# Context padded by the host and all opening loads on SyncE; cross keys stored once per part, loaded in two row groups

## What was changed

The host pads the context to 13 times 128 rows and lays it out by partition. SyncE issues all opening loads, in a new order; the modulation weights are a load apart from those of q, k and v. In VectorE's order the first statistics come ahead of the modulation, and one split of k goes to GpSimd. The stack is ordered by product and then by head dimension, where it was the other way round. In DRAM the keys are stored in four slots, parts 0, 1, 0 and 2, where there were six rows; the loads take slots 0 to 3 as 32 rows and slots 0 and 1 again as 16 rows, for all heads. In layer 0 the first three chunks are loaded ahead of the last chunk's store. Changed counts of waits are left out.

```diff
-PAIRS = ((0, 0), (0, 1), (0, 2), (1, 0), (1, 1), (2, 0))
-RUNS = ((0, 3), (3, 5), (5, 6))
+PAIRS = ((0, 0), (0, 1), (1, 0), (0, 2), (2, 0), (1, 1))
+SLOTS = (0, 1, 0, 2)
...
-        self.kc_dram = dram("kc_dram", (2, NH // 2, 2, STACK, S), BF16)
+        self.kc_dram = dram("kc_dram", (2, NH // 2, 2, len(SLOTS), HD, S), BF16)
...
 def store_k(sp, rows, cols, parts, signal):
 
-    dst = part_rows(rows, cols)
-    for j0, j1 in RUNS:
-        sp.dma_start(dst[:, j0:j1, :], parts[:, 0:j1 - j0, :]).then_inc(signal.sem, 16)
+    for slot, part in enumerate(SLOTS):
+        sp.dma_start(rows[:, :, slot, :, cols].rearrange("h f d c -> (h f) d c"), parts[:, part, :]).then_inc(signal.sem, 16)
...
 class Opening, sp:
-        first, last = W_OFF[0][0]["so"], W_OFF[0][0]["co"]
+        qkv, rest, late = W_OFF[0][0]["q"], W_OFF[0][0]["so"], W_OFF[0][0]["co"]
         sp.dma_start(p.x[:], p.io["x"]).then_inc(s["x_in"].sem, 16)
         sp.dma_start(p.const[:], p.io["const"]).then_inc(s["x_in"].sem, 16)
-        sp.dma_start(p.w[:, 0, 0:first, :], p.io["w0"][:, 0:first, :]).then_inc(s["mod_in"].sem, 16)
-        sp.dma_start(p.w[:, 0, first:last, :], p.io["w0"][:, first:last, :]).then_inc(s["w_in"].sem, 16)
+        sp.dma_start(p.cond[:], p.io["cond"]).then_inc(s["cond_in"].sem, 16)
+        sp.dma_start(p.w[:, 0, 0:qkv, :], p.io["w0"][:, 0:qkv, :]).then_inc(s["mod_in"].sem, 16)
+        sp.dma_start(p.vec[:, 0, 0:V_OFF[0][1]], p.io["v0"]).then_inc(s["mod_in"].sem, 16)
+        for (j0, j1), here in zip(self.CTX[0:2], self.arrived[0:2]):
+            sp.dma_start(self.raw[:, 0, j0:j1, :], p.io["ctx"][:, j0:j1, :]).then_inc(here.sem, 16)
+        sp.dma_start(p.w[:, 0, qkv:rest, :], p.io["w0"][:, qkv:rest, :]).then_inc(s["qkv_in"].sem, 16)
+        for (j0, j1), here in zip(self.CTX[2:], self.arrived[2:]):
+            sp.dma_start(self.raw[:, 0, j0:j1, :], p.io["ctx"][:, j0:j1, :]).then_inc(here.sem, 16)
+        sp.dma_start(p.w[:, 0, rest:late, :], p.io["w0"][:, rest:late, :]).then_inc(s["w_in"].sem, 16)
         sp.dma_start(p.place[:], p.io["place"]).then_inc(s["placed"].sem, 16)
...
 class Opening, act:
-        act.dma_start(p.cond[:], p.io["cond"]).then_inc(s["mod_in"].sem, 16)
-        act.dma_start(p.vec[:, 0, 0:V_OFF[0][1]], p.io["v0"]).then_inc(s["mod_in"].sem, 16)
-        for (j0, j1), here in zip(self.CTX[:-1], self.arrived):
-            act.dma_start(self.raw[:, 0, j0:j1, :], p.io["ctx"][0, j0 * P:j1 * P, :].rearrange("(j p) d -> p j d", p=P)).then_inc(here.sem, 16)
-        full = (CT - 1) * P
-        act.wait_ge(s["zeros"].sem, s["zeros"].at(1))
-        act.dma_start(self.raw[0:S - full, 0, CT - 1, :], p.io["ctx"][0, full:S, :]).then_inc(self.arrived[-1].sem, 16)
         nc.scalar.preload_act_table_set(SILU)
-        act.wait_ge(s["mod_in"].sem, s["mod_in"].at(48))
+        act.wait_ge(s["cond_in"].sem, s["cond_in"].at(16))
         nc.scalar.activation(p.cact[:], p.cond[:], ACT.Silu).then_inc(s["cact"].sem, 1)
...
 class Opening, dve:
+        statistics(0)
         n_mod, at, to = dict(L_WEIGHTS[0])["mod"], V_OFF[0][0]["mod"], p.modv[:, 0]
...
         last.then_inc(s["mod"].sem, 1)
-        statistics(0)
         statistics(1)
...
-        self.split(dve, nc.vector, s["qsplit"], 8, "k", 1)
...
 class Opening, pool:
-        nc.gpsimd.memset(self.raw[:, 0, CT - 1, :], 0.0).then_inc(s["zeros"].sem, 1)
...
         self.split(pool, nc.gpsimd, s["ksplit"], 0, "k", 0)
+        self.split(pool, nc.gpsimd, s["ksplit"], 4, "k", 1)
...
     def load_keys(self, sp, cols):
-        k_st = self.p.k_flat[:].rearrange("p (t h c) -> p t h c", t=NG, h=2)
-        for t in range(NG):
+        k_st = self.p.k_flat[:].rearrange("p (h c) -> p h c", c=S)
+        for j0, j1 in ((0, len(SLOTS)), (len(SLOTS), GROUPS)):
             for hf in range(2):
-                rows = slice(HALF * hf + STACK_AT, HALF * hf + STACK_AT + STACK)
-                sp.dma_start(k_st[rows, t, :, cols], self.p.kc_dram[self.layer % 2, 2 * t:2 * t + 2, hf, :, cols].rearrange("h r c -> r h c")).then_inc(self.s["loaded"].sem, 16)
+                rows = slice(HALF * hf + STACK_AT + HD * j0, HALF * hf + STACK_AT + HD * j1)
+                sp.dma_start(k_st[rows, :, cols], self.p.kc_dram[self.layer % 2, :, hf, 0:j1 - j0, :, cols].rearrange("h i d c -> (i d) h c")).then_inc(self.s["loaded"].sem, 16)
...
 def stage_self, sync, layer 0:
                 for c, (c0, w) in enumerate(C_CHUNKS):
+                    if c == 3:
+                        sp.wait_ge(g["kst0"].sem, g["kst0"].at(128))
+                        sp.wait_ge(g["kst1"].sem, g["kst1"].at(64))
+                        onward.load_keys(sp, slice(0, C_CHUNKS[3][0]))
                     sp.wait_ge(g[f"kp{c % 2}"].sem, g[f"kp{c % 2}"].at(c // 2 + 1))
                     store_k(sp, p.kc_dram[0], slice(c0, c0 + w), k3[:, c, :, 0:w], g[f"kst{c % 2}"])
                 for k in range(2):
-                    sp.wait_ge(g[f"kst{k}"].sem, g[f"kst{k}"].at(96))
-                onward.load_keys(sp, slice(0, S))
+                    sp.wait_ge(g[f"kst{k}"].sem, g[f"kst{k}"].at(128))
+                onward.load_keys(sp, slice(C_CHUNKS[3][0], S))
...
 def own:
-    return {"x": x.reshape(TOK, D).T, "cond": cond.T, "ctx": ctx, "ctxT": ctx.transpose(0, 2, 1)}
+    rows = np.zeros((CT * P, D), np.float32)
+    rows[0:S] = ctx[0]
+    return {"x": x.reshape(TOK, D).T, "cond": cond.T, "ctx": rows.reshape(CT, P, D).transpose(1, 0, 2), "ctxT": ctx.transpose(0, 2, 1)}
```

More of the change, by code:

```diff
@@ L155, in sig @@
         return self.signals[name]
-def part_rows(rows, cols):
-    return rows[:, :, :, cols].rearrange("h f (d j) c -> (h f d) j c", j=GROUPS)
 def store_k(sp, rows, cols, parts, signal):
-    dst = part_rows(rows, cols)
-    for j0, j1 in RUNS:
-        sp.dma_start(dst[:, j0:j1, :], parts[:, 0:j1 - j0, :]).then_inc(signal.sem, 16)
+    for slot, part in enumerate(SLOTS):
+        sp.dma_start(rows[:, :, slot, :, cols].rearrange("h f d c -> (h f) d c"), parts[:, part, :]).then_inc(signal.sem, 16)
 def keep_warm(p, bank, n):
@@ L205, in __init__ @@
         self.p, self.raw, self.normed, self.vs, self.kf = p, raw, normed, vs, kf
-        names = ("zeros", "x_in", "mod_in", "w_in", "placed", "rest_in", "cact", "mean", "xc", "sq", "var", "ln", "rstd", "xn", "h", "mod_mm", "mod_add", "mod",
+        names = ("zeros", "x_in", "cond_in", "mod_in", "qkv_in", "w_in", "placed", "rest_in", "cact", "mod_mm", "mod_add", "mod",
                  "proj", "out", "qsplit", "ksplit", "eps", "stats", "aggr", "cln", "crstd", "norm", "turned", "copied", "kproj", "kout")
         self.s = {n: p.sig("og_" + n) for n in names}
+        self.shared = ("mean", "xc", "sq", "var", "ln", "rstd", "xn", "h")
+        self.s.update({n: p.sig("n_" + n) for n in self.shared})
         self.arrived = [p.sig(f"og_ctx{k}") for k in range(len(self.CTX))]
@@ L239, in sp @@
         sp.dma_start(p.id_bf[:], p.io["id_bf"]).then_inc(s["placed"].sem, 16)
-        sp.dma_start(p.w[:, 0, last:W_OFF[0][1], :], p.io["w0"][:, last:W_OFF[0][1], :]).then_inc(s["rest_in"].sem, 16)
+        sp.dma_start(p.w[:, 0, late:W_OFF[0][1], :], p.io["w0"][:, late:W_OFF[0][1], :]).then_inc(s["rest_in"].sem, 16)
         sp.dma_start(p.sel[:], p.io["sel"]).then_inc(s["rest_in"].sem, 16)
@@ L252, in pe @@
             nc.tensor.matmul(self.stat[:, c, 0:CH], p.const[:, C_MEAN, :], self.f[:, c, :], start=True, stop=True).then_inc(s["var"].sem, 1)
-        pe.wait_ge(s["mod_in"].sem, s["mod_in"].at(48))
+        pe.wait_ge(s["mod_in"].sem, s["mod_in"].at(32))
         pe.wait_ge(s["cact"].sem, s["cact"].at(1))
@@ L258, in pe @@
         last.then_inc(s["mod_mm"].sem, 1)
+        pe.wait_ge(s["qkv_in"].sem, s["qkv_in"].at(16))
         for c in range(NC):
@@ L304, in act @@
             nc.scalar.activation(self.f[:, c, :], self.h[:, c, :], ACT.Square).then_inc(s["sq"].sem, 1)
+        act.wait_ge(s["mod_in"].sem, s["mod_in"].at(32))
         for c in range(NC):
@@ L319, in act @@
                 if c == 0:
-                    act.wait_ge(s["zeros"].sem, s["zeros"].at(3))
+                    act.wait_ge(s["zeros"].sem, s["zeros"].at(2))
                 ins = nc.scalar.activation(self.vs[:, 0, c:c + 1, :, 0:HD], src.rearrange("p (k h d) -> p k h d", k=1, d=HD), ACT.Copy)
@@ L357, in statistics @@
             dve.wait_ge(self.arrived[q].sem, self.arrived[q].at(16))
-            if q == len(self.CTX) - 1:
-                dve.wait_ge(s["zeros"].sem, s["zeros"].at(1))
             for j in range(*self.CTX[q]):
@@ L384, in dve @@
             nc.vector.tensor_tensor(self.h[:, c, :], self.h[:, c, :], self.rstd[:, c, :], ALU.mult).then_inc(s["xn"].sem, 1)
+        statistics(0)
         n_mod, at, to = dict(L_WEIGHTS[0])["mod"], V_OFF[0][0]["mod"], p.modv[:, 0]
-        dve.wait_ge(s["mod_in"].sem, s["mod_in"].at(48))
+        dve.wait_ge(s["mod_in"].sem, s["mod_in"].at(32))
         dve.wait_ge(s["mod_mm"].sem, s["mod_mm"].at(1))
@@ L419, in pool, with done @@
```

(17 more changed lines are left out.)

## What the kernel has to compute

```python
x_norm = modulate(_ln(x), shift_a, scale_a)          # layer 0
q, k, v = jnp.split(x_norm @ W_qkv + b_qkv, 3, axis=-1)
x = x + gate_a[:, None] * (attention(q, k, v) @ W_proj + b_proj)   # 16 heads of 8
q_c = _ln(x) @ W_qc + b_qc
k_c, v_c = jnp.split(_ln(context) @ W_kvc + b_kvc, 2, axis=-1)
x = x + softmax(q_c @ k_c.T * hd ** -0.5) @ v_c @ W_cproj + b_cproj   # 1601 keys
x = x + gate_m[:, None] * mlp(modulate(_ln(x), shift_m, scale_m))
x = layer1(x, cond, context)   # the same stages, with rotary positions
x = layer2(x, cond, context)   # cross-attention over the 16 largest scores
x = layer3(x, ...)             # cross-attention, router and experts
```

## The kernel as it stood

| | before |
|---|---|
| median of 3 runs | 735.03 us (734.36 to 749.0) |
| profiled execution, its own time | 735.65 us |
| its span, slowest core | 733.9 us |
| PE / DVE / ACT / POOL busy | 78% / 68% / 58% / 14% |
| granted TensorE clock, mean of that core | 0.903 |
| opening; self-attention of layer 0 | 0 to 33.1 us; 33.1 to 82.4 us |
| DMA to landing, key stores and loads | 2.8 / 7.4 / 14.9 us (least, median, most) |

### Its profile

The page is one execution under the profiler, slowest core; times in us unless marked ns, Lnnn a source line. Parts: engine busy times, 40 slices in busy tenths (PEclk is TensorE's granted clock), DMA queues, the critical chain, the costliest instruction groups (busy, mean ns, idle before and its releaser), DMA issues. The chain is left out here.

```text
span 733.9 us, 16138 instructions; the slowest of 8 cores (723.2 to 733.9 us)
## 1 busy us (share of the span) xinstructions
PE 569.8 (78%) x6632; PEld 347.2 (47%) x6656; DVE 502.6 (68%) x841; ACT 427.7 (58%) x777; POOL 105.0 (14%) x305
## 2 busy tenths in 40 slices
PE   4588489999897888999899863387577757588996
PEld 3345234565654534655654521245354434355665
DVE  2572386776257387687246459999999995898154
ACT  3254237768534427778544454687768677676444
POOL 5062003451013000420002000000000000000010
PEclk9999889999999999999998985588967888888999
DMA  8148910241019010530026040000000000000000
GB/s 243 64 105 79 187 83 2 36 69 36 15 25 230 3 46 2 77 62 3 2 38 98 2 189 0 1 1 1 1 1 1 1 1 1 2 1 2 2 0 8
DMA packets 18235, 31.58 MB, mean 43 GB/s; under 512 B 2348, under 2 KB 14194, under 8 KB 17522
## 3 DMA queue, kind: packets, MB, share of 16 engines
q1 hardware_dynamic: 16212, 29.71, 18.8%
q10 hardware_dynamic: 1950, 0.83, 0.5%
HBM read 23.03 MB, written 7.51 MB: 42 GB/s over the span
## 5 line engine op out<-in xcount | busy, mean ns | idle before, releaser
L1842 DVE TENSOR_REDUCE mpart<-ring 128x1 f32<-128x400 f32 (+1 forms) x256 | 130.2, 568 | 37.1 <-PE ring L1570 36.1
L1750 ACT ACTIVATE prob<-x_ps 128x1024 f32<-128x1024 f32 (+1 forms) x112 | 102.7, 965 | 9.2 <-PE x_ps L1649 8.5
L2595 ACT ACTIVATE prob<-xa_ps 128x512 f32<-128x512 f32 (+2 forms) x107 | 61.9, 598 | 31.2 <-PE xa_ps L2223 22.2
L2506 ACT ACTIVATE un<-s_sb 128x1601 fp8e4<-128x1601 f32 x31 | 47.7, 1538 | 42.9 <-DVE s_sb L2875 42.2
L2219 PE MATMUL xa_ps<-neg_id,un 128*128 128x128 bf16 (+1 forms) x364 | 42.9, 252 | 37.5 <-ACT prob L2595 37.5
L1570 PE MATMUL ring<-k_st,q_st 64*128 64x400 bf16 (+1 forms) x256 | 58.9, 342 | 13.9 <-DMA k_st<-kc_dram 6.9
L1664 PE MATMUL av_ps<-prob,va 128*9 128x128 f32 (+1 forms) x1664 | 66.5, 274 | 0.4 <-ACT o_sb L1755 0.3
L2083 PE MATMUL ring<-k_st,q_st 128*128 128x400 bf16 (+1 forms) x128 | 43.0, 412 | 24.2 <-ACT s_sb L2516 19.4
L2866 DVE MAX8 mpart<-s_sb 128x8 f32<-128x1601 f32 x32 | 56.8, 1817 | 5.2 <-ACT s_sb L2516 5.2
L2516 ACT ACTIVATE s_sb<-ring 128x400 f32<-128x400 f32 (+1 forms) x128 | 58.9, 527 | 1.4 <-PE ring L2083 0.4
L2875 DVE MATCH_REPLACE8 s_sb<-m8b,s_sb 128x1601 f32<-128x1601 f32 x32 | 57.7, 1813 | 0.0
(11 more groups left out here) (451 smaller groups left out, 982.0 us busy)
## 6 DMA issues: line engine op xcount, KB each, us to landing
k_st<-kc_dram SPq DMA_DIRECT2D x24, 300.2 KB, 10.0
kc_dram<-k SPq DMA_DIRECT2D x9, 300.0 KB, 6.0
ctx_t<-in_ctxT SPq DMA_DIRECT2D x3, 800.5 KB, 6.0
w<-in_w SPq DMA_DIRECT2D x1, 2048.0 KB, 10.4
w<-in_w SPq DMA_DIRECT2D x1, 1856.0 KB, 16.3
kc_dram<-k SPq DMA_DIRECT2D x9, 200.0 KB, 6.8
w<-in_w SPq DMA_DIRECT2D x1, 1664.0 KB, 6.3
table<-in_rope SPq DMA_DIRECT2D x1, 1601.0 KB, 13.7
```

What stands on the lines that cost most here:

```text
L1750: nc.scalar.activation(prob[0:size, k % NPROB, :, 0:w], x_ps[0:size, 2 * (k % 2):2 * (k % 2) + 2, 0:w], ACT.Exp, scale=HEAD_SCALE).then_in ...
L1842: nc.vector.tensor_reduce(mpart[:, n % 4, 2 * hf + pl, c:c + 1], ring_ps[:, plan.at["s", n, i] % BANKS, 0:chunks[c][1]], AX.X, ALU.max).th ...
L2595: nc.scalar.activation(prob[0:size, s % NPROB, 0:w], x_ps[0:size, s % XBANKS, 0:w], ACT.Exp, scale=HEAD_SCALE).then_inc(g["exp"].sem, 1)
```

## A guess before measuring

The prediction took the kernel to wait for transfers where the change acts, in the opening and before the first cross-attention. From 735 us it took 9.5 (opening), 4.5 (keys) and 1 (clock), giving 720 us, range 715 to 727.

## Timing with the edit

Run time went down by 1.6%.

| | before | after |
|---|---|---|
| median, device time | 734.69 us (4 runs) | 722.25 us (720.68 to 724.15, 4 runs) |
| ratio, 95% interval | | 0.9838 (0.9812 to 0.9863) |
| profiled execution: span, slowest core | 733.9 us | 718.9 us |
| median span of the cores, die 0 / die 1 | 726.6 / 729.3 us | 717.0 / 718.0 us |
| granted TensorE clock, die medians | 0.911 / 0.907 | 0.907 / 0.907 |

The time falls by 1.6%; the interval, 1.4% to 1.9%, holds neither no change nor 2%. The ratio is taken from the runs without the disturbed ones.

What follows compares the result with a forecast made beforehand.

Steps and rivals of the forecast that it cites:

- The opening: Start of the kernel: modulation weights and context loaded first bring the normalisation from 24.49 to near 15 us; saves 9.5 us.
- The normalisation: In the opening: starts near 15 instead of 24.49 us; its 3.4 us and all behind it keep their length.
- the loads beside the context at 5 MB: Opening before the change: the context arrives in pieces on ScalarE's queue, beside SyncE's 5 MB.
- The keys: Layer 0, before the first cross-attention: keys at 52 to 56 us of the stage instead of 58; saves about 4.5 of 6.89 us.
- a faster clock: Behind the first cross-attention's wait for keys: a shorter idle stretch may keep the clock up, 1 us.
- The step that failed: Key stores: a chunk is stored in 512 rows instead of 768, so the backlog shrinks by a third.
- The load of three chunks ahead of the last store: Layer 0 keys: three quarters loaded ahead in 11 to 13 us, then a store of 4 and a load of 5.
- The later layers load under other work and give nothing: Key loads after layer 0: hidden under other work, so no gain was counted for them.
- The rival: Long FIFO and smaller packets delay placement matrices and last keys beyond the context's gain: about 739 us; chance of slower 0.02.
- The sum: Whole kernel: 735 - 9.5 - 4.5 - 1 = 720 us.

Runs made afterwards that it cites:

- run 13: Not a run's label: the text says the kernel before, unchanged, was "run 13 times more later on"; it took 732.9 us.

## Looking back

### Why the time fell by 12 us, and where the prediction was off

The main cause is the order in which the opening's loads arrive and are signalled. With the modulation weights and the context ahead of 3 MB that is needed later, and with a semaphore of its own for the conditioning vector, ScalarE forms its first value at 4.0 us instead of 9.2, VectorE's statistics wait for the context on one core alone, 0.3 us, where they waited 4.4 to 5.9 us on every core, and the opening ends at 23.9 us instead of 31.8 (median of the cores). The new opening alone, with keys stored and loaded as before, took 723.49 us: 1.3% of the 1.6% that the whole change gives. The host's padded layout isn't needed for it: with the context still in pieces of 512 bytes but in the new order the opening ended at 23.5 us; with the padded layout on the old queues it ended at 27.9, because the context was then in time but ScalarE's first value still came at 9.4 us (core 0). Load order, single queue, semaphores and VectorE's new order were changed together, and no run tells their shares.

- The opening, forecast to save 9.5 us, all on the path: right in mechanism. The normalisation was forecast near 15 us and starts at 16.0 on the slowest core (15.8 on core 0); the forecast left out that VectorE, done with the aggregates at 14.5, waits 1.5 us for ScalarE's reciprocal root. The size was read off the slowest core, where the opening goes from 33.1 to 23.7; the median core gains 7.9. In the kernel before, the cores' openings end between 30.1 and 33.5 us, so one core's row overstates what the typical core gets. The prediction also put the loads beside the context at 5 MB; SyncE's queue moves 3.9 MB in the opening before.
- The keys, forecast to save 4.5 us of a wait of 6.9 us and 1 us by a faster clock: the first cross-attention falls from 130.4 to 126.1 us on the median core, near the forecast, but partly by luck. The keys were forecast to land 52 to 56 us into the stage (its own terms add up to 52 to 54) and to be needed at 51, so that some wait would stay. None stayed on all but one core, where it is 0.3. The step that failed took a stored chunk at two thirds of the old cost, in proportion to its rows. The DMA engines' time for the stores fell from 21.0 to 6.4 us. The load of three chunks ahead of the last store, which the forecast counted on, brings nothing: without it the kernel took 720.91 us, ratio 0.9836, with no wait either. As for the sizes, the wait was 6.9 us on the core in the rows but 3.95 on the median core, which gained 4.3 in all, so that the clock gave 0.4 there at most.
- "The later layers load under other work and give nothing": this step failed. Layer 1's self-attention got 2.3 us longer (44.9 to 47.2). The new loads in groups of 32 and 16 rows move 204 and then 128 GB/s on core 0, where the old form moved 175 and 193, and TensorE stops for 2.9 us instead of 1.35 inside a group of matmuls that waits for no engine. With layer 1's loads in the old form the stage took 44.9 us again. The stop ends 2.3 to 2.8 us after a 16 KB packet of instructions starts (one core of 58 apart), and that packet starts 20.2 us into the stage instead of 18.9: TensorE's instructions come late. Work that hides a transfer from waits didn't hide it from this stop.
- The rival, a late placement matrix or late last keys and 739 us, didn't come: no engine waits for the placement matrix in the opening, and the cross-attention waits for keys on one core alone, 0.3 us.
- The sum: 9.5 + 5.5 forecast, 15 us; 7.9 + 4.3 - 2.3 measured in the three stages, 9.9. The other stages give 1.2, of which 0.8 lies in layer 1's cross-attention, where keys are stored in the new form as well: 11.1 in all. The device time fell by 12.4 between medians; the kernel before, run 13 times more later on, took 732.9 us, so a part of the 12.4 may be chance. The forecast of 720 us was 2 us too low, from the missed stop and from sizing on the slowest core.

Open stays what makes the instruction packet start late, and why a stored row costs the DMA engines less than half of what it did.

### What to carry to other kernels

Order the first loads by when their reader needs them, give each early reader its own semaphore, and check this before changing layouts. Count a transfer's cost by the engines' busy share over its stretch, not by rows or bytes. Look for engines that stop without a releaser in every stage where the transfers are full, also in stages that wait for none, and compare the stop with the packets of the instruction queues. Size a gain on the median core, as the slowest one changes from run to run.

### What the runs showed of the hardware

- Stores of 2.46 MB from SBUF, in rows of 800 or 802 bytes with up to three parts in one transfer, kept the 16 engines at 0.88 for 23.9 us; 1.64 MB with one part in each transfer kept them at 0.35 for 18.4 us.
- Loads into 16 partitions moved 128 GB/s at full engine share, those into 32 partitions 204 GB/s, with rows of 3,202 bytes in both (core 0).
- TensorE can stop for its instructions while the DMA queues are full: on 58 cores of eight kernels it resumed 2.3 to 2.8 us (once 3.5) after a 16 KB packet of queue q8, kind instruction, started, and on six cores where that packet started by 17.6 us into the stage there was no stop.
- In layer 1's self-attention the stage length follows TensorE's stop: with the new opening and the old keys three cores have no stop and take 43.50 to 43.55 us, while after the change a core with a stop of 3.9 takes 48.19. A stop costs more than itself; around the one of 3.9 us the granted clock shows 0.93 and then 0.73 for 5 us each.
